# Products over block-diagonal matrices, divided in two along their zero blocks

## The chip, the cores and the metric

The kernel runs on the 8 cores of one Trainium2 chip, each core with one sequence of the batch, and no core talks to another. The metric is the device time of the slowest core, in microseconds. Each core has a tensor engine (PE, with its weight loads shown as PEld), a vector engine (DVE), a scalar engine (ACT), a general engine (POOL) and a sync engine (SP) that issues most transfers.

## What is computed

The input is 8 sequences of 1024 tokens with 128 channels. A feed-forward block, a mixer with a long convolution, and the same feed-forward block again are each added to the residual. Cut to what matters here:

```python
x = x + 0.5 * ffn(layernorm(x))
x = x + mixer(layernorm(x))
x = x + 0.5 * ffn(layernorm(x))

# in the mixer, for every channel: three projections with a short convolution, then
h = jnp.sum(residues[:, :, None] * jnp.exp(log_poles * t[None, None, :]), axis=1)   # 16 poles a channel
xv = x1 * v
yconv = irfft(rfft(xv, n=2 * L) * rfft(h, n=2 * L))[..., :L]                        # y = causal convolution of xv and h
y = (yconv + xv * D_skip[None, :, None]) * x2
```

## The kernel before

Each core keeps its 1024 tokens as 8 tiles of 128 and works in blocks of two tiles (256 tokens). In order: the first feed-forward block over 4 blocks, the mixer's projections over 4 blocks, the convolution over the whole sequence, the gated MLP of the mixer, and the second feed-forward block. Every engine has its own program, written out by hand, and the engines are tied by semaphores; an engine stops at a wait until the named count is reached, and everything behind the wait on that engine stops too.

The convolution uses that h is a sum of 16 decaying exponentials a channel. The sequence is cut into 32 chunks of 32 tokens. The partition axis of `xvT` holds 4 groups of 32 partitions ("quads"), one for the tokens of a chunk in each quarter of the channels, and the matrices are block diagonal over these quads:

- **State products (L499 to L505).** For each of 32 values of `n` a float32 product of `v_mat[:, n, :]` (128 rows, 64 columns: in quad q's 32 rows only the 16 columns of q are not zero) with `xvT[:, n, :]` (128 rows, 32 columns, one for each chunk). The result, 64 partitions by 32, goes to the lower or the upper half of the partitions (`h`) of `ps_state[g]`. In the trace one float32 product shows as two weight loads and two matmuls. Group g signals `state_mm`, on which DVE's `scan(g)` waits (L1046 to L1051): it carries the states from chunk to chunk.
- **T products (L512 to L515).** 96 float16 products on the whole array, for the part of the convolution inside a chunk. `xvT`, `t_mat` are split into a high and a low float16 part, so each needs three products.
- **Warming products (L519).** Four products of ones, behind the waits for the transfer of `q_mat` and for the second scan.
- **Products of the carried states (L520 to L530).** For each of 16 values of `m`, three part products and two halves `h`: `qm_parts[half, m, :, part]` (64 rows, 128 columns: quad q's 16 rows have only q's 32 columns not zero) with `rhs[half, before]` (64 rows, 31 columns), added to `ps_y[:, h * NM + m, 1:NC]`, 96 in all. The two halves use different rows of the array. The first 48 (g = 0) wait for `state_split` and `state_rest` 1, the other 48 for 2; these come from ACT (`state_split_hi`) and DVE (`state_lo_part`, L1053 to L1057). The last product signals `conv_mm`, for which DVE's `turn_y(0)` (L1067) waits; `gate_y`, `project_out` and all that follows hang on that.

The zero blocks are written as zeros, so that each product may run over all its rows and columns. ps_y lies in two banks of PSUM, one for each `h`; `ps_state[0]` and `ps_state[1]` lie in one bank each.

Of the kernel before, what the change touches and what calls it, by code (L numbers as in the profile page):

```python
# [11 lines left out]
P = 128  # L12
# [16 lines left out]
NC = L // C  # L29
# [3 lines left out]
NM = C // 2  # L33
HALF = QUADS * S
# [23 lines left out]
def macaron_core(nc, x, w1t, w2t, smalls, pole_rows, residue_rows, mix_w, mlp_w, out):  # L58
    with ExitStack() as ctx:
        def sb(name, shape, dt=F32):  # L60
            return ctx.enter_context(nc.sbuf_tensor(name, shape, dt))
# [41 lines left out]
        v_mat, q_mat, t_mat = sb("v_mat", [P, C, HALF]), sb("q_mat", [P, NM, P]), sb("t_mat", [P, C, P])  # L103
        decay, decay_c = sb("decay", [P, NM]), sb("decay_c", [P, NM, NC])

        def parts(t):
            return t.bitcast(F16).rearrange("p n (t h) -> p n t h", h=2)

        imp_parts = impulse[:, :].bitcast(F16).rearrange("p (t h) -> p t h", h=2)
        q_parts, qm_parts, tm_parts = parts(q_pairs[:, :, :]), parts(q_mat[:, :, :]), parts(t_mat[:, :, :])  # L110
# [16 lines left out]
        xvT, xvT_hi, xvT_lo = sb("xvT", [P, C, NC]), sb("xvT_hi", [P, C, NC], F16), sb("xvT_lo", [P, C, NC], F16)  # L127
# [8 lines left out]
        ps_y = ctx.enter_context(nc.psum_tensor("banks12", [P, C, NC], F32))  # L136
        bank = {n: ctx.enter_context(nc.psum_tensor(f"bank{n}", [P, 2, BT], F32)) for n in (0, 3, 4, 5, 6, 7)}
        ps_ffn1T, ps_mixT, ps_ffn2T, ps_zT = bank[0][:, 0, :], bank[7][:, 0, :], bank[7][:, 1, :], bank[7][:, 0, :]
        ps_state = [bank[n][:, 0, :] for n in (0, 7)]
# [130 lines left out]
        def interleaved(g):  # L270

            ms = range(g * NM // 2, (g + 1) * NM // 2)
            return [h * NM + m for m in ms for h in range(2)]
# [56 lines left out]
        def _(pe):  # L330
# [168 lines left out]
            for g in range(2):  # L499
                for n in interleaved(g):  # L500
                    h, m = divmod(n, NM)
                    k = m % (NM // 2) * NC
                    last = pe.matmul(ps_state[g][h * HALF:(h + 1) * HALF, k:k + NC], v_mat[:, n, :],  # L503
                                     xvT[:, n, :], start=True, stop=True, skip_group_check=True)
                last.then_inc(state_mm, 1)  # L505


# [4 lines left out]
            for n in range(C):  # L512
                for part, rhs in ((0, xvT_hi), (0, xvT_lo), (1, xvT_hi)):
                    pe.matmul(ps_y[:, n, :], tm_parts[:, n, :, part], rhs[:, n, :],  # L514
                              start=n % NM == 0 and part == 0 and rhs is xvT_hi, stop=False, skip_group_check=True)  # L515
# [4 lines left out]
            for g in range(2):  # L520
                pe.wait_ge(state_split, g + 1)
                pe.wait_ge(state_rest, g + 1)
                for m in range(g * NM // 2, (g + 1) * NM // 2):
                    before = slice(m * NC, (m + 1) * NC - 1)
                    for part, rhs in ((0, state_hi), (0, state_lo), (1, state_hi)):
                        for h in range(2):
                            half = slice(h * HALF, (h + 1) * HALF)
                            last = pe.matmul(ps_y[:, h * NM + m, 1:NC], qm_parts[half, m, :, part],
                                             rhs[half, before], start=False, stop=True, skip_group_check=True)
            last.then_inc(conv_mm, 1)  # L530

            def project_out(p):
# [846 lines left out]
```

## Time and profile before

| | |
|---|---|
| median of 3 runs | 84.05 us (83.7 to 84.55) |
| the profiled execution | 84.24 us |
| span of its slowest core, 5 | 82.5 us |
| spans of the 8 cores | 79.2 to 82.5 us |
| PE busy | 70.0 us (85%), 760 matmuls |
| weight loads busy | 58.4 us (71%), 760 loads |
| DVE busy | 66.5 us (81%) |
| ACT busy | 51.2 us (62%) |
| POOL busy | 40.4 us (49%) |

The profile is of one execution, on its slowest core unless a core is named, and times are from the first instruction of that core. Matmuls overlap, so the mean duration of one is longer than the distance between two. "Issue" is time in which an engine waited for nothing that the profile shows.

### The profile page before, as it was taken

To read this page: it belongs to the slowest core of one execution; us is meant where nothing else is said; L and a number is where in the kernel's file an instruction comes from. 1 tells how busy PE (TensorE), PEld (TensorE's weight loads), DVE (VectorE), ACT (ScalarE), POOL (GpSimd) and SP (SyncE) were. 2 spreads that over 40 slices of the span, in tenths; PEclk is the share of its full clock that TensorE was granted. 3 is DMA by queue.
4 is the path that set the end of the run, shared out by engine and by line. 5 is a ranking of instruction groups with operands and counts; after the bars stand their busy time and mean duration, and the time that the engine had idled before them with its cause. 6 is when DMAs were issued, how large, how long until landed. Compare 5 with 4: busy or idle time off the path is not lost.

```text
span 82.5 us, 2103 instructions; the slowest of 8 cores (79.2 to 82.5 us)
## 1 busy us (share of the span) xinstructions
PE 70.0 (85%) x760; PEld 58.4 (71%) x760; DVE 66.5 (81%) x213; ACT 51.2 (62%) x133; POOL 40.4 (49%) x62
## 2 busy tenths in 40 slices
PE   3872995599999999999699867959989999999960
PEld 2402663289997999799598735759979999679840
DVE  4953999999579998666999398789798988997770
ACT  3816591967287999964969512745360699858700
POOL 6661069857075558979700003690620305976800
PEclk9999999999999999999999999999999999999999
DMA  1379975500000000188121000000000000002203
GB/s 15 84 160 316 375 275 77 62 4 16 0 0 8 0 0 4 19 136 138 31 50 24 0 8 4 0 0 0 0 12 0 0 0 0 0 0 68 68 18 109
DMA packets 12678, 4.29 MB, mean 52 GB/s; under 512 B 10998, under 2 KB 11896, under 8 KB 12668
## 3 DMA queue, kind: packets, MB, share of 16 engines
q1 hardware_dynamic: 12660, 4.15, 20.8%
q8 instruction: 6, 0.10, 0.6%
q10 hardware_dynamic: 8, 0.01, 0.2%
q14 instruction: 4, 0.03, 0.2%
HBM read 3.07 MB, written 0.56 MB: 44 GB/s over the span
## 4 chain that ended last, share of the span: by engine, by line
PE 52%; DVE 22%; issue 10%; POOL 9%; ACT 4%; POOLq 0%; DVEq 0%; ACTq 0%
PE bank L383 10%; PE bank L576 4%; PE bank L334 3%; POOL rstd L1199 3%; PE banks L514 3%; PE bank L412 3%; PE bank L413 3%; PE bank L416 3%; PE banks L355 3%; POOL r_z L1199 3%; DVE bn L819 3%; PE bank L503 2%; PE banks L356 2%; DVE quad_of L966 2%; DVE h_lo L868 2%
## 5 line engine op out<-in xcount | busy, mean ns | idle before, releaser
L1199 POOL TENSOR_TENSOR rstd<-var,mhalf 128x2 f32<-128x2 f32 x12 | 9.2, 763 | 21.7 <-DVE var L833 15.8
L383 PE MATMUL bank<-w_wide,h 128*128 128x128 f32 x64 | 11.9, 315 | 0.0
L651 ACT ACTIVATE h<-banks,small_in 128x256 f32<-128x256 f32 x20 | 8.3, 481 | 3.0 <-PE banks L356 3.0
L383 PEld LDWEIGHTS bank<-w_wide,h 128*128 128x128 f32 x64 | 9.7, 218 | 0.1
L1199 POOL TENSOR_TENSOR r_z<-z_ss,mhalf 128x2 f32<-128x2 f32 x4 | 2.9, 714 | 13.3 <-DVE sq L1091 8.7
L779 ACT ACTIVATE g<-bank 112x256 f32<-112x256 f32 x12 | 4.6, 384 | 6.2 <-PE bank L564 5.5
L842 DVE TENSOR_SCALAR xn<-xres,mv,rstd 128x128 f32<-128x128 f32 x16 | 7.2, 491 | 1.2 <-POOL rstd L1199 0.8
L355 PE MATMUL banks<-xnT_hi,w 128*128 128x256 f16 x24 | 7.1, 325 | 1.1 <-DVE xnT_lo L858 1.0
L452 PE MATMUL bank<-ones_h 128*128 128x256 f16 x29 | 6.3, 362 | 1.3 <-DVE ones_h L959 1.3
L356 PE MATMUL banks<-xnT_lo,w 128*128 128x256 f16 x24 | 7.1, 323 | 0.0
L562 PE MATMUL bank<-zT_hi,l_hi 128*112 128x256 f16 x24 | 6.6, 274 | 0.0
L563 PE MATMUL bank<-zT_lo,l_hi 128*112 128x256 f16 x24 | 6.5, 272 | 0.0
L564 PE MATMUL bank<-zT_hi,l_lo 128*112 128x256 f16 x24 | 6.5, 272 | 0.0
L576 PE MATMUL bank<-mlpw,gg 112*128 112x128 f32 x48 | 6.1, 277 | 0.3 <-DVE gg L1114 0.3
L372 PE MATMUL bank<-w,h_hi 128*128 128x128 f16 x32 | 6.0, 227 | 0.5 <-DVE h_lo L868 0.4
L868 DVE TENSOR_TENSOR h_lo<-h,h_hi 128x256 f16<-128x256 f32 x9 | 5.8, 647 | 0.4 <-ACT h_hi L654 0.3
L576 PEld LDWEIGHTS bank<-mlpw,gg 112*128 112x128 f32 x48 | 5.7, 192 | 0.6 <-DVE gg L1114 0.6
L373 PE MATMUL bank<-w,h_lo 128*128 128x128 f16 x32 | 5.9, 225 | 0.0
L819 DVE BATCH_NORM_STATS2 bn<-xres 128x6 f32<-128x128 f32 x24 | 5.7, 278 | 0.2
L412 PE MATMUL bank<-xinT_hi,wk_hi 128*128 128x256 f16 (+1 forms) x24 | 5.4, 266 | 0.0
L413 PE MATMUL bank<-xinT_hi,wk_lo 128*128 128x256 f16 (+1 forms) x24 | 5.4, 265 | 0.0
L1114 DVE TENSOR_TENSOR gg<-bank,g 112x256 f32<-112x256 f32 x12 | 4.9, 418 | 0.6 <-ACT g L779 0.4
(171 smaller groups left out, 219.8 us busy)
## 6 DMA issues: line engine op xcount, KB each, us to landing
mlpw<-mlp_w SPq DMA_DIRECT2D x1, 592.0 KB, 7.8
mixw<-mix_w SPq DMA_DIRECT2D x1, 576.0 KB, 6.6
t_mat<-impulse_dram SPq DMA_DIRECT2D x4, 128.0 KB, 3.7
out<-xres SPq DMA_DIRECT2D x3, 128.0 KB, 2.1
xres<-x SPq DMA_DIRECT2D x2, 128.0 KB, 4.0
w_raw<-w1t SPq DMA_DIRECT2D x1, 256.0 KB, 5.3
w_raw<-w2t SPq DMA_DIRECT2D x1, 256.0 KB, 5.0
res_rows<-residue_rows SPq DMA_DIRECT2D x1, 256.0 KB, 5.2
```

The lines of the kernel that those rows point to most:

```text
L355: pe.matmul(o, w1[:, cut], xnT_hi[:, n % 2, :], start=True, stop=False)
L356: pe.matmul(o, w1[:, cut], xnT_lo[:, n % 2, :], start=False, stop=True).then_inc(up_done, 1)
L383: pe.matmul(o, h32[:, n % 2, f, cut], w2_wide[:, f - 1 if f else 0, :], start=False, stop=False)
L412: pe.matmul(o, wk_hi[:, k, wc], xinT_hi[:, at.start + k:at.stop + k], start=k == 0, stop=False)
L413: pe.matmul(o, wk_lo[:, k, wc], xinT_hi[:, at.start + k:at.stop + k], start=False, stop=False)
L562: pe.matmul(o, l12_hi[:, m, :], zT_hi[:, i % 2, :], start=True, stop=False)
L576: last = pe.matmul(o, gg[:, i, f, cut], l3[:, f, :], start=f == 0, stop=f == NG - 1)
L651: act.activation(h32[:, n % 2, f, :], ps, ACT.Gelu, bias=bias).then_inc(gelu_done, 1)
L819: last = dve.bn_stats(bn[:, which, t, :], xres[:, t, :])
L842: last = dve.tensor_scalar(dst[:, t, :], xres[:, tile, :], mv[:, which, tile, 0:1], rstd[:, which, tile:tile + 1], ALU.subtract, ALU.mult)
L868: dve.tensor_tensor(h_lo[:, n % 2, f, :], h32[:, n % 2, f, :], h_hi[:, n % 2, f, :], ALU.subtract)\
L1199: return pool.tensor_tensor(dst[:, at], src[:, at], mhalf[:, at], ALU.pow)
```

## The change

Each state product and each product of the carried states becomes two, one for the upper two quads and one for the lower two, with half the rows and half the columns; the blocks left out hold zeros. State products have 64 rows and 32 columns of weights, products of the carried states 32 rows and 64 columns. The four pieces of a pair of halves lie on four different parts of the array and follow each other in turn. Nothing else is changed: no wait, no transfer, no other engine.

```diff
                 for n in interleaved(g):
                     h, m = divmod(n, NM)
                     k = m % (NM // 2) * NC
-                    last = pe.matmul(ps_state[g][h * HALF:(h + 1) * HALF, k:k + NC], v_mat[:, n, :],
-                                     xvT[:, n, :], start=True, stop=True, skip_group_check=True)
+                    for r in range(2):
+                        rows, to = slice(r * P // 2, (r + 1) * P // 2), slice(r * HALF // 2, (r + 1) * HALF // 2)
+                        last = pe.matmul(ps_state[g][h * HALF + to.start:h * HALF + to.stop, k:k + NC],
+                                         v_mat[rows, n, to], xvT[rows, n, :], start=True, stop=True,
+                                         skip_group_check=True)
                 last.then_inc(state_mm, 1)
...
                     for part, rhs in ((0, state_hi), (0, state_lo), (1, state_hi)):
-                        for h in range(2):
-                            half = slice(h * HALF, (h + 1) * HALF)
-                            last = pe.matmul(ps_y[:, h * NM + m, 1:NC], qm_parts[half, m, :, part],
-                                             rhs[half, before], start=False, stop=True, skip_group_check=True)
+                        for h, r in ((0, 0), (0, 1), (1, 0), (1, 1)):
+                            rows = slice(h * HALF + r * HALF // 2, h * HALF + (r + 1) * HALF // 2)
+                            to = slice(r * P // 2, (r + 1) * P // 2)
+                            last = pe.matmul(ps_y[to, h * NM + m, 1:NC], qm_parts[rows, m, to, part],
+                                             rhs[rows, before], start=False, stop=True, skip_group_check=True)
             last.then_inc(conv_mm, 1)
```

## Rows read from the trace of the kernel before

**Rows 1.** Cores of the run: span, mean granted clock of PE.
```profile
core 0: 82.3 us, clock 0.959
core 1: 80.3 us, clock 1.000
...
core 5: 82.5 us, clock 1.000
```

**Rows 2.** Chain that ended last, core 5, 38 to 53: start, us, what.
```profile
40.26 2.06 PE bank L503 x64
42.32 2.50 PE banks L514 x96
44.82 0.46 PE bank L452 x4
45.28 0.70 PE banks L528 x48
...
46.00 0.34 PE banks L528 x14
46.34 0.23 issue
46.58 0.61 PE banks L528 x34
```

**Rows 3.** The same chain on core 2, 42 to 46.4.
```profile
43.02 0.70 PE banks L528 x48
...
43.74 0.34 PE banks L528 x14
44.08 1.55 issue
```

**Rows 4.** DMA queues, whole span: packets, MB, share of 16 engines.
```profile
q8 instruction: 6, 0.10, 0.6%
```

**Rows 5.** Packets starting in 24.95:75.12, 43.79:47.65 (core 5), 41.65:46.76 (core 2), 41.70:45.43 (core 6).
```profile
q8 instruction: 6, 0.10, 0.9%
...
q8 instruction: 2, 0.03, 4.3%
...
q8 instruction: 2, 0.03, 4.2%
...
q8 instruction: 2, 0.03, 3.7%
```

**Rows 6.** Two stretches of core 5: length, engines' busy us (instructions), clock, DMA share, GB/s.
```profile
24.96:75.11 50.15, 46.14 (x614) 41.02 (x613) 42.45 (x138) 33.94 (x94) 24.24 (x33) 1.00 0.11 18
45.20:45.82 0.62, 0.62 (x49) 0.61 (x48) 0.62 (x2) 0.62 (x3) 0.00 (x0) 1.00 0.00 0
```

**Rows 7.** Groups of instructions by shape, PE and PEld: busy us, mean ns, idle before.
```profile
L503 PE MATMUL bank<-xvT,v_mat 128*64 128x32 f32 x64 | 2.1, 223 | 0.7 <-DVE xvT L955 0.7
...
L562 PEld LDWEIGHTS bank<-zT_hi,l_hi 128*112 128x112 f16 x24 | 3.1, 130 | 0.2 <-DVE zT_lo L1109 0.2
...
L514 PEld LDWEIGHTS banks<-xvT_hi,t_mat 128*128 128x128 f16 x64 | 2.5, 96 | 0.0
```

**Rows 8.** Timeline of DVE, core 5: start, us, what.
```profile
43.86 0.68 DVE L1050 TENSOR_TENSOR_SCAN state<-decay_c,bank 128x256 f32<-128x256 f32 x1
...
45.44 0.42 DVE L1056 SCALAR_TENSOR_TENSOR state_lo<-state,state_hi 128x256 f16<-128x256 f32 x1
```

**Rows 9.** Waits of PE, core 0, 40 to 47: total us, times, longest.
```profile
PE bank L452 <- DMA q_mat<-q_pairs: 1.3, 1, 1.3
```

**Rows 10.** Stretches of core 0, then of core 2, columns as in rows 6.
```profile
46.70:53.30 6.60, 6.11 (x26) 4.89 (x25) 5.33 (x20) 1.47 (x8) 1.82 (x3) 0.50 0.00 1
...
45.20:48.50 3.30, 2.87 (x45) 2.22 (x44) 1.74 (x7) 0.24 (x2) 0.00 (x0) 0.50 0.02 5
```

**Rows 11.** Line L528 on core 0, then core 1: durations ns, first and last start us.
```profile
L528 PE MATMUL banks<-state_hi,q_mat x64: 172/173/187, 45.1 to 46.3; 64*128 64x31 f16 x64
...
L528 PE MATMUL banks<-state_hi,q_mat x64: 172/173/187, 43.1 to 44.8; 64*128 64x31 f16 x64
```

## The prediction, made before the changed kernel was run

> **What bounds the kernel now.** I read the cores first: the slowest, core 5, spans 82.5 us, core 0 82.3, core 1 80.3 [rows 1]. Then the chain that ended last, from 40 to 48 us [rows 2]: it lies wholly on PE, which does the 32 state products (64 float32 passes) in 2.06 us, the 96 T products in 2.50, four warming products in 0.46 and the 96 products of the carried states (L528) from 45.28 to 47.19, where DVE's first turn of y follows at once. So this stretch sets the end, and what L528 ends later, the kernel ends later.
>
> But the products of L528 aren't what fills that time. 48 pass in 0.62 us, 12.6 ns each [rows 6]; the chain shows 48, 14, then 0.23 us of "issue", then 34. PE stops after the 62nd of 96, in the middle of a row of products that have no wait between them. Core 2 stops at the same place, after 48 + 14, for 1.55 us [rows 3]. The same place on two cores at different moments, with nothing that the profile names as releaser: what is late is the code. The profile has a queue for it: six packets of kind "instruction", 0.10 MB, so 16 to 17 KB each [rows 4]. On core 5 one starts at 43.80 and the next at 47.64 [rows 5]; PE goes on at 46.58 [rows 2], 2.78 after the first one's start, and the next packet starts 1.06 after PE went on. On core 2 they start at 41.66 and 46.75 [rows 5], and PE goes on at 44.08 + 1.55 = 45.63 [rows 3], 3.97 after the start. Core 6 gives the shortest interval, 3.72 (41.70 to 45.42) [rows 5]. The first and the last of the six start at 24.96 and 75.11 [rows 5]; in these five blocks PE carried out 614 matmuls and 613 weight loads [rows 6], so a block is some 245 of these, and about 250 with the waits, which that count leaves out. My reading: code comes in blocks of 250 instructions, the fetch of a block starts when PE enters the block before it, and a block can't come more often than every 3.7 to 5.1 us. The T products take 26 ns for a load and a matmul (2.50 us by 96) [rows 2], 3.25 us a block: they run just at the rate at which code comes, and anything shorter outruns it.
>
> The Trainium skill, page "Runtime: NRT & Kernel Launch", section "Instruction fetch mechanics", has blocks of 16 KiB, 256 instructions, and calls the crossing mostly hidden. The size agrees with the packets [rows 4]; the "mostly hidden" doesn't hold here, where a crossing shows 0.23 and 1.55 us of bare issue [rows 2, 3]. By that rule nothing below would be lost to code, and the sum would be the first rival's.
>
> **The change, part by part.** *What is issued.* State products: 32 become 64, each two float32 passes as now (32 products are 64 rows [rows 7]), so 64 more loads and 64 more matmuls. L528: 96 become 192, 96 more of each. 320 more instructions, over one more block of code, all between 40 and 50 us. No wait, DMA, semaphore or other engine's instruction is moved; the last product still signals.
>
> *State products.* Now 32 ns a pass (2.06 by 64). Not in the trace: passes on 64 rows by 32 columns. Bounds: 8 ns, if four truly run abreast (a quarter of 32), and 32, if nothing runs abreast. I take 16: the nearest rows are L528 now, two halves of the rows side by side at 12.6 ns [rows 6], against 26 for a T product on the whole array [rows 2]; two row halves alternate here too. Then 128 by 16 = 2.05 us, as long as before. Were it shorter, little would follow: DVE's second scan ends at 44.54 (43.86 + 0.68) [rows 8], behind work that doesn't wait for PE, and the warming products wait for that, so L528 could come 0.3 us earlier at most (44.82 against 44.54).
>
> *L528's own rate.* Now 12.6 ns. Bounds: 6.3, if four tiles run abreast where two do, and 26, the T product's. I take 6.3: the four tiles all differ in their rows, as the two of now do, and those halve the 26 of the whole array. 192 by 6.3 = 1.2 us, as 96 by 12.6 now: no gain either way.
>
> On weight loads a rule speaks against the change: the Trainium skill, page "TensorEngine Tiling (Array Packing)", section "Tile-to-Partition Mapping", says that column tiling disables the fast weight load. The trace fits it as far as it goes: a load of 128 float16 columns shows 96 ns, one of only 112 columns 130, 34 more for fewer columns [rows 7]. By that rule L528's products would come towards the upper bound, and the sum would be the third rival's.
>
> *Code.* I count back from the stop. It lies 125 instructions behind L528's first (62 pairs and a wait). 128 more state instructions ahead of it move that block's edge to just ahead of L528's first product. The edge before lies 250 earlier: L528's lead of 3, 8 of warming and some 3 waits, 192 of T products, then about 50, or 25 pairs, before the end of the 128 state pairs, so at the 103rd. The next edge lies 250 behind the first: in L528 after about its 123rd of 192.
>
> Sum on core 5:
> - State products start at 40.26, as now. The 103rd pair: 40.26 + 103 x 0.016 = 41.9. The packet then starts some 0.6 later (now: the 36th T product is at 42.32 + 36 x 0.026 = 43.2, the packet at 43.80): 42.5. Its code is there 2.78 later, 45.3.
> - PE is ready for L528 at 40.26 + 2.05 + 2.50 + 0.46 = 45.3, so it starts as now (45.28).
> - The next packet starts 1.06 after that edge, 46.36; its code is there at 49.14.
> - Meanwhile 123 products by 6.3 ns end at 46.1, so PE stands for some 3 us. Then 69 x 6.3 ns = 0.43: the last at 49.57 instead of 47.19, 2.38 later.
> - The clock. After such stops now PE's clock falls: on core 0, where PE waited 1.3 us for the q_mat transfer [rows 9], and on core 2 after the 1.55 us stop, the granted clock is 0.50 (1.2 GHz) in 46.7 to 53.3 and in 45.2 to 48.5 [rows 10]. What that costs: from L528's last start [rows 11] to the span's end it is 82.3 - 46.3 = 36.0 on core 0, whose mean clock is 0.959, against 80.3 - 44.8 = 35.5 on core 1, at 1.000 [rows 1]. Core 5 has 1.000 now, so it has this 0.5 still to lose.
>
> 2.38 + 0.5 = 2.9 us. Core 0 comes to the same: L528 starts at 45.1 and stops at the same edge, 45.1 + 1.06 + 2.78 + 0.43 = 49.4 instead of 46.3, 82.3 + 3.1 = 85.4 against core 5's 82.5 + 2.9 = 85.4. The profiled execution took 84.24 (its span and 1.7 around it), 84.24 + 2.9 = 87.1; it stood 0.19 above the median of the runs, 84.05, so 86.9 is forecast. Its own bounds: state passes at 8 ns, core 6's interval, no loss of clock give a last product near 49.1, 85.8; core 2's 3.97 in place of 2.78 and a tail at 26 ns (69 x 0.026 = 1.8) give 45.3 + 1.06 + 3.97 + 1.8 = 52.1, 89.3.
>
> **Rivals.** *First, faster: code comes in time and four tiles take turns.* For: on core 0 L528 ran from 45.1 to 46.3 [rows 11], 96 x 12.6, without a stop. Against: the stops of cores 5 and 2. L528's second half can't start before DVE's second low part ends at 45.44 + 0.42 = 45.86 [rows 8]; then 96 by 6.3 = 0.6, the last at 46.6 instead of 47.19: 84.05 - 0.6 = 83.4. It decides if the code behind the 123rd product is there by about 46.4.
>
> The page "TensorEngine Tiling (Array Packing)" of the Trainium skill, section "Tiling Modes", lets tiles load and multiply independently of each other; this rival is that rule with nothing in its way.
>
> *Second: code in time, but PE issues at 12.6 ns at best.* L528's halves each take 96 x 12.6 = 1.2 us: 45.28 to 46.5, then to 47.7, 0.5 later: 84.6, within the measurement's reach of no change. For: no row shows products closer than 12.6 on average. Against: again the stops.
>
> *Third: the stop and slow loads together.* L528 at 26 ns: 123 products hide in the wait for code (45.3 + 3.2 = 48.5), the other 69 take 1.8 from 49.14, the last at 50.9: 3.75 later, with the clock 4.25: 88.3. For: the loads of 112 columns [rows 7].
>
> **How the numbers follow.** Forecast 0.70; first rival 0.06, second 0.06, third 0.18. About 1%, 0.84 us, is what a measurement can tell from no change. Slower by over 1%: the forecast, the third, and a little of the second: 0.89. Within 1%: most of the second and two thirds of the first: 0.09. Faster: 0.02. The range leaves out the first two and the far ends of the others: 85.3 to 88.7, the likeliest case's own being 85.8 to 88.2.
>
> **What would show it.** In the profile after: 128 matmul rows at the state products over some 2 us; L528 with 192 rows, stopped once, near its 123rd, for 2 to 3 us of "issue", on every core; a seventh instruction packet, and two of them some 3.8 us apart around that stop; a granted clock of 0.50 after it on cores that hold 1.00 now. I am wrong if L528 shows no stop, or if one lies in the state products or T products, or if the passes themselves are what fills the time.

## The result, and the profile after

The changed kernel takes 87.53 us, median of four runs (86.8 to 87.61), against 84.3 for the kernel before on the same chip (four runs); the ratio is 1.044, 95% interval 1.0385 to 1.0495. A kernel's executions fall into a faster and a slower state; the medians are of all of them, the ratios of the fast ones alone, so a ratio isn't always that of the two medians. The change makes it slower, by more than the 86.9 forecast and within the range of 85.3 to 88.7. The profiled execution took 86.8 us, the fastest of the four, with a span of 85.0 on core 2.

Three of the cores, which answer to [rows 1] (the other five span 82.6 to 84.7 us):

```profile
core 0: 82.6 us, clock 0.914
core 1: 84.4 us, clock 0.912
core 2: 85.0 us, clock 0.920
```

The chain on core 1 between 42 and 49 us (start, us, what), beside [rows 2, 3]. The carried products stand at L532 in the changed kernel:

```profile
39.83 2.86 DMA q_mat<-q_pairs
...
42.73 0.61 PE bank L452 x4
43.34 1.19 PE banks L532 x119
44.54 2.42 issue
46.96 1.08 PE banks L532 x50
```

There is one bare stop of 2.42 us. The chain leaves some of the products out of its counts, so here are the instructions of L532 alone on core 1, by stretches (length, PE busy us and count, PEld busy us and count, granted clock, DMA share, GB/s):

```profile
43.20:44.60 1.40, 1.26 (x126) 1.17 (x127) 1.00 0.06 12
44.60:46.90 2.30, 0.00 (x0) 0.00 (x0) 0.73 0.00 0
46.90:47.90 1.00, 0.94 (x66) 0.94 (x65) 0.50 0.00 0
```

126 products, a stop, 66 products. The 127th load has gone out and its product hasn't. All eight cores show the same 126 and 66, with a stop of 1.87 to 2.47 us between them. On core 1 the clock is 0.50 for the last 66. Core 6 has the longest stop and still the full clock behind it (rows of L532 as above):

```profile
43.60:46.00 2.40, 0.00 (x0) 0.00 (x0) 1.00 0.00 0
46.00:46.80 0.80, 0.71 (x66) 0.61 (x65) 1.00 0.00 0
```

There the last 66 keep PE busy for 0.71 us, on the other seven cores for 1.07 to 1.09.

The queue of code has a seventh packet, as against [rows 4], and three of its packets start within 7.9 us on core 1, at 40.11, 44.18 and 47.98. The first row below is the whole span, the others are packets that start in 40.10:44.19 and in 44.17:47.99:

```profile
q8 instruction: 7, 0.11, 0.6%
...
q8 instruction: 2, 0.03, 4.0%
...
q8 instruction: 2, 0.03, 4.3%
```

PE goes on at 46.96, 2.78 us after the packet of 44.18 began; it was 2.78 on core 5 before [rows 2, 5]. Over the eight cores it is 2.3 to 2.8.

By shape the groups answer to [rows 7]; the state products are at L505:

```profile
L505 PE MATMUL bank<-xvT,v_mat 64*32 64x32 f32 x128 | 1.6, 196 | 0.7 <-DVE xvT L959 0.7
...
L532 PEld LDWEIGHTS banks<-state_hi,q_mat 32*64 32x64 f16 x128 | 2.1, 121 | 0.2 <-issue 0.2
```

Line L532 on cores 0 and 1 (durations in ns: shortest, median, longest; first and last start in us) beside [rows 11], a load of core 1 with them:

```profile
L532 PE MATMUL banks<-state_hi,q_mat x128: 172/178/231, 42.2 to 46.4; 32*64 32x31 f16 x128
...
L532 PE MATMUL banks<-state_hi,q_mat x128: 171/178/231, 43.3 to 47.8; 32*64 32x31 f16 x128
...
L532 PEld LDWEIGHTS banks<-state_hi,q_mat x128: 101/108/152, 43.3 to 47.8; 32*64 32x64 f16 x128
```

And core 1's clock in a stretch behind it beside [rows 10], columns as in [rows 6]:

```profile
46.00:55.50 9.50, 8.05 (x96) 6.82 (x96) 6.15 (x21) 1.85 (x10) 2.45 (x4) 0.50 0.01 3
```

From the first to the last of the carried products it is now 4.2 us on core 0 and 4.5 on core 1, where it was 1.2 and 1.7. On core 1 the last product comes 3.0 us later than before (47.8 against 44.8), and what follows takes 84.4 - 47.8 = 36.6 instead of 35.5: 3.0 + 1.1 = 4.1, the whole of 84.4 - 80.3. Core 0 shows 0.3 in all: its state products began 1.5 us earlier in this execution (37.2 against 38.7), and in the execution before it stood 1.3 us for the transfer of `q_mat` [rows 9], where here it waited 0.4 for DVE's second scan. So whole spans of one core in two executions are no clean comparison. Counted from its first state product to its end, each of the eight cores takes longer than in the execution before, by 1.6 to 4.3 us (45.3 to 46.7 against 41.8 to 44.1).

### The profile page after: what moved, and what is told of

It reads as the page before. It is cut to its first block, busy times and chain, and to the rows that moved or that the text cites. A ratio compares the mean times of both kernels' runs of the same rounds, so it can differ in the third digit from the quotient of the medians.

```text
span 85.0 us, 2423 instructions; the slowest of 8 cores (82.6 to 85.0 us)
## 1 busy us (share of the span) xinstructions
PE 71.1 (84%) x920; PEld 60.2 (71%) x920; DVE 66.9 (79%) x213; ACT 50.9 (60%) x133; POOL 40.3 (47%) x62
## 4 chain that ended last, share of the span: by engine, by line
PE 36%; DVE 20%; issue 11%; ACT 9%; SPq 9%; POOL 7%; DMA 5%; POOLq 0%; DVEq 0%
SPq L320 6%; PE bank L383 5%; DMA q_mat<-q_pairs 5%; PE bank L544 5%; ACT t_mat L632 4%; PE bank L580 3%; DVE xn L846 3%; POOL rstd L1203 3%; SPq L314 3%; PE bank L334 3%; PE banks L532 3%; DVE bn L823 3%; PE bank L566 2%; PE bank L568 2%; PE bank L567 2%
## 5 line engine op out<-in xcount | busy, mean ns | idle before, releaser
L383 PE MATMUL bank<-w_wide,h 128*128 128x128 f32 x64 | 11.1, 300 | 0.0
L1203 POOL TENSOR_TENSOR r_z<-z_ss,mhalf 128x2 f32<-128x2 f32 x4 | 2.9, 714 | 17.2 <-DVE sq L1095 12.6
L383 PEld LDWEIGHTS bank<-w_wide,h 128*128 128x128 f32 x64 | 9.1, 205 | 0.1
L846 DVE TENSOR_SCALAR xn<-xres,mv,rstd 128x128 f32<-128x128 f32 x16 | 7.7, 524 | 1.2 <-POOL rstd L1203 0.8
L566 PE MATMUL bank<-zT_hi,l_hi 128*112 128x256 f16 x24 | 7.1, 294 | 0.0
L568 PE MATMUL bank<-zT_hi,l_lo 128*112 128x256 f16 x24 | 7.0, 291 | 0.0
L567 PE MATMUL bank<-zT_lo,l_hi 128*112 128x256 f16 x24 | 7.0, 291 | 0.0
L452 PEld LDWEIGHTS bank<-ones_h 128*128 128x128 f16 x29 | 3.6, 135 | 3.3 <-DVE ones_h L963 1.3
L768 ACT ACTIVATE sq<-y_sb 128x129 f32<-128x129 f32 x7 | 2.1, 305 | 6.0 <-DVE y_sb L1089 6.0
L1074 DVE STREAM_TRANSPOSE yT<-banks 128x256 f32<-128x256 f32 (+1 forms) x5 | 1.8, 383 | 4.7 <-PE banks L532 4.7
L872 DVE TENSOR_TENSOR h_lo<-h,h_hi 128x256 f16<-128x256 f32 x9 | 5.2, 576 | 0.4 <-ACT h_hi L658 0.3
```

The costliest lines, as they stand in the source:

```text
L383: pe.matmul(o, h32[:, n % 2, f, cut], w2_wide[:, f - 1 if f else 0, :], start=False, stop=False)
L452: pe.matmul(ps, ones_h[:, 0:P], ones_h[:], start=True, stop=True)
L566: pe.matmul(o, l12_hi[:, m, :], zT_hi[:, i % 2, :], start=True, stop=False)
L567: pe.matmul(o, l12_hi[:, m, :], zT_lo[:, i % 2, :], start=False, stop=False)
L568: last = pe.matmul(o, l12_lo[:, m, :], zT_hi[:, i % 2, :], start=False, stop=True)
L846: last = dve.tensor_scalar(dst[:, t, :], xres[:, tile, :], mv[:, which, tile, 0:1], rstd[:, which, tile:tile + 1], ALU.subtract, ALU.mult)
```

## The experiments

The theory to be tested: code comes in blocks of 256 instructions, about one in 3.8 us at best, and the 320 added instructions push a block's edge into the carried products. The rivals: the products cost by their number; the stop belongs to their shape or to their banks (the parts of PSUM that they write); the standing still is made good later, and the loss is something else.

**State products alone divided.** The edit of the change at the state products, without the one at the carried products:

```diff
-                    last = pe.matmul(ps_state[g][h * HALF:(h + 1) * HALF, k:k + NC], v_mat[:, n, :],
+                    for r in range(2):
...
+                                         v_mat[rows, n, to], xvT[rows, n, :], start=True, stop=True,
```

> Only the state products are divided (128 instructions more); the products of the carried states stay as before. Theory (code comes in blocks of some 250 instructions, at best one every 3.8 us): the block's edge that lay after the 62nd of 96 carried products moves to just ahead of the first one, the next edge lies some 60 instructions behind the last one, so there is no stop inside them on any core; the state passes take about 9 ns as in the changed kernel; time 83.3 to 84.3 us, 0.5 us either side of before or a little faster. Rival (the divided products cost by their number, code plays no part): 128 of the 320 added instructions, so 0.4 of the 3.4 us, about 85.5 us.

Ratio 0.9957 (0.9915 to 1.0). On none of the eight cores does PE stop for code inside the 96 carried products. The chain of core 5, where the carried products are L531:

```profile
42.55 0.70 PE banks L531 x48
43.25 0.02 issue
43.26 0.78 PE banks L531 x48
```

48 and 48, with no "issue" after 48 + 14. The rival had some 85.5 us, which the interval leaves out. So 128 of the 320 instructions cost nothing that shows, and the rival that prices by number falls. The edge was moved by 128 instructions, and the stop is gone.

**Carried products alone divided.** The other half of the change:

```diff
-                        for h in range(2):
-                            half = slice(h * HALF, (h + 1) * HALF)
...
+                        for h, r in ((0, 0), (0, 1), (1, 0), (1, 1)):
```

> Only the products of the carried states are divided (192 instructions more). Theory: two stops inside them, one after the 62nd product as before and one 256 instructions later, after about the 190th of 192; the second block comes some 3.8 us after the first, so the convolution ends about 3.3 us later than before and the time is 87.3 to 88.5 us, no better than the whole change though it adds fewer instructions. Rival (cost by number): 0.6 of the 3.4 us, about 86.2 us, and no second stop.

87.48 us, ratio 1.0377 (1.0284 to 1.0469): nearly the whole loss with 192 instead of 320 added instructions. The chain of core 4, where the carried products are L529:

```profile
42.59 0.61 PE banks L529 x61
43.20 0.75 issue
43.95 1.21 PE banks L529 x122
45.16 2.62 issue
47.78 0.23 PE banks L529 x2
```

and the instructions of L529 there by stretches, since the chain leaves some out:

```profile
42.40:43.25 0.85, 0.68 (x63) 0.58 (x63) 1.00 0.00 0
43.90:45.20 1.30, 1.21 (x127) 1.12 (x128) 1.00 0.06 13
...
47.70:48.00 0.30, 0.22 (x2) 0.12 (x1) 0.50 0.00 0
```

Two stops here, after the 63rd and after the 190th, and for the sake of the last two products of 192 PE stands 2.62 us. The second block arrives 47.78 - 43.95 = 3.83 us after the first. The second stop shows on all eight cores, for 1.80 to 2.70 us; the first, which was expected too, only on cores 0, 3 and 4 (0.17 to 0.75 us), so on the others its code was there in time. A shape or a bank can't tell the last two products from the 127 before them.

**The edge moved.** The changed kernel with 40 small products added where PE waits at the start:

```diff
             keep_warm(ps_x2, 8)
+            for _ in range(40):
+                pe.matmul(ps_x2[:, 0:1], ones_h[:, 0:P], ones_h[:, 0:1], start=True, stop=True)
```

> The changed kernel with 40 products of one column each, 80 instructions, added among the first warming products, where PE waits anyway. Theory: every edge moves 80 instructions ahead, so the stop in the carried products moves from after the 126th to after the 86th on every core, and the time stays within 0.7 us of the changed kernel's. Rival (the stop belongs to the products themselves, to their parts of the array or their banks): it stays after the 126th.

87.13 us (86.94 to 87.62). The chain of core 7, L519 the T products, L534 the carried products:

```profile
41.26 1.61 PE banks L519 x60
42.88 1.12 issue
43.99 1.07 PE banks L519 x36
...
47.07 0.68 issue
```

and the instructions of L534 there by stretches:

```profile
45.60:47.00 1.40, 1.29 (x87) 1.25 (x87) 0.50 0.00 0
...
47.70:49.40 1.70, 1.62 (x105) 1.51 (x105) 0.50 0.05 10
```

The stop left the 126th product and stands after the 87th, 39 earlier, on all eight cores, so it belongs to the place in the code and not to the products. I had not expected the other one, after the 60th T product and on all eight cores too: 80 instructions earlier, the edge that had lain just ahead of the carried products lies inside the T products, and its block wasn't there yet. Moving the edges shifted the wait and didn't remove it: the two rows show 1.12 + 0.68 = 1.8 us of bare issue here and up to 3.4 on core 3, where the changed kernel had one stop of 1.87 to 2.47.

**A wait in place of the products.** The kernel before, with no product added; PE waits between the halves of the carried products for three more copies of ACT:

```diff
             for g in range(2):
+                if g == 1:
+                    pe.wait_ge(held, 1)
                 pe.wait_ge(state_split, g + 1)
...
             input_norm(range(2 * T4, TILES))
+            for j in range(3):
+                last = act.activation(idle_out[:, j, :], x2_raw[:, 0:512], ACT.Copy)
+            last.then_inc(held, 1)
```

> The kernel before, with no added product: PE alone waits between the two halves of the carried products until ACT has done three more copies (0.8 us each) behind its last normalisation of the input, where ACT stands idle. On a core like 5 of the profile before, the second half begins near 49.0 us instead of 46.0. Theory (the standing still is the whole loss, with the lower clock after it): 85.3 to 86.8 us, granted clock 0.50 after the wait on most cores. Rival (the stop is paid for later by slack, and the loss came from the divided products): within 0.5 us of before.

86.36 us, ratio 1.0192 (1.0121 to 1.0263). The chain of core 0, then the stretch of core 0 behind it (columns as in [rows 6]):

```profile
44.72 1.54 ACT u_sb L749 x4
46.26 1.57 ACT idle_out L763 x3
...
47.87 0.77 PE banks L532 x48
```

```profile
49.00:52.00 3.00, 2.50 (x11) 1.49 (x10) 2.43 (x10) 0.40 (x2) 0.47 (x1) 0.50 0.00 0
```

Standing still is enough for a loss: the interval lies above 1, so later slack doesn't pay it back, and on core 0 the clock is 0.50 behind it too. The loss is less than the change's, and why isn't shown in full. The wait ends when ACT is done, so a core that begins its carried products late stands less: 1.3 and 0.6 us on cores 4 and 7, 2.2 on the other six. And on cores 1, 2, 5, 6 and 7 the clock is 1.00 again from 50 us on, earlier than on any core after the change.

**The supply of code by itself.** The kernel before with 512 products in the new form at PE's end:

```diff
+            for _ in range(128):
+                for h, r in ((0, 0), (0, 1), (1, 0), (1, 1)):
...
+                    pe.matmul(bank[5 + h][to, 0, 0:NC - 1], qm_parts[rows, 0, to, 0], state_hi[rows, 0:NC - 1],
+                              start=True, stop=True, skip_group_check=True)
```

> The kernel before, with 512 more products at PE's very end, in the form of the divided carried products (32 rows, 64 columns, 31 columns moved, four parts of the array in turn, no wait between them); their results are not used. Theory: the stream runs at about 8 ns a product inside a block and stops every 128 products; from one block's edge to the next it takes 3.7 to 4.0 us, so 512 products take some 12 us and the time is 93 to 96 us. Rival (code comes as fast as PE takes it): 512 x 8 ns = 4.1 us without stops, of which the last additions and the output hide half: about 86 us.

One execution, 93.61 us. The products of the added line on core 5 in one stretch, columns as for L532 above, and the chain there:

```profile
81.40:82.60 1.20, 1.20 (x128) 1.10 (x128) 1.00 0.05 14
```

```profile
79.00 2.37 issue
81.37 1.23 PE bank L621 x123
82.60 2.23 issue
84.83 1.90 PE bank L621 x66
86.72 1.56 issue
88.28 0.88 PE bank L621 x29
```

Between the first two stops lie exactly 128 products (the stretch above), a load and a matmul each: 256 instructions. From one arrival to the next it is 84.83 - 81.37 = 3.46 and 88.28 - 84.83 = 3.45 us, somewhat less than the 3.7 to 4.0 expected; over the eight cores it is 3.45 to 4.01, twelve of the sixteen intervals at 3.45 or 3.46. In the second experiment it was 3.83 on core 4 and 3.55 on core 0. The clock was 0.50 behind the second stop (84.8 to 86.8), where the 128 products took 1.90 us instead of 1.20, and the interval didn't change with it.

**The better half again, and with the warming products ahead of the transfer's wait.**

> The kernel with the state products alone divided, once more: ratio 0.990 to 1.000 to before. Theory: the stop after the 62nd carried product is gone, which shortens the cores that had it; cores that wait for the transfer of q_mat gain nothing, so the slowest core gains little. Rival (the gain was chance): ratio 1.00.

```diff
-            pe.wait_ge(q_placed, 16 * 2 * QUADS)
             pe.wait_ge(scanned, 2)
             keep_warm(ps_warm, 4)
+            pe.wait_ge(q_placed, 16 * 2 * QUADS)
```

> State products alone divided, and the four warming products put ahead of the wait for the transfer of q_mat instead of behind it. Theory: on cores where that transfer lands last, the carried products begin up to 0.45 us sooner, the time is 0.2 to 0.45 us below the kernel with the state products alone divided. Rival (the products then meet a PE that stood still just before, at the lower clock): no gain, or 0.3 us lost.

State products alone divided: 0.9969 (0.9899 to 1.0038). Here too the 96 carried products pass without a stop for code, but on core 3 the state passes have one of 0.6 us, at the edge before, after the 101st of 128:

```profile
38.40:39.45 1.05, 0.98 (x101) 0.99 (x101) 1.00 0.29 44
...
40.15:40.70 0.55, 0.44 (x27) 0.33 (x27) 1.00 0.26 46
```

So this half isn't free of the limit either; on this core the landing of `q_mat`, for which PE waits 1.6 us behind the T products, hides it. With the warming products first: 83.7 us, 0.9942 (0.989 to 0.9995). On core 2 of the latter the carried products follow the landing at once:

```profile
41.15 3.59 DMA q_mat<-q_pairs
...
44.79 1.39 PE banks L531 x96
```

This version is the fastest here, 0.6% below the kernel before, and its interval ends just short of 1. What the reordering adds to the divided state products, 0.2 to 0.45 us by its own forecast, isn't settled, since the two intervals overlap.

## Why the prediction came out

- **The stop.** Forecast after about the 123rd of 192 carried products, on every core, from counting instructions back from the 62nd. It stands after the 126th, on every core. The 3 products are the 250 instructions that I took for a block, where the stream of the fifth experiment shows 256. The page "Runtime: NRT & Kernel Launch" of the Trainium skill, section "Instruction fetch mechanics", gives 256, and that agrees; the "mostly hidden" of that section of the Trainium skill doesn't hold here, in a stretch whose instructions take 4 to 13 ns each and whose crossing shows 1.87 to 2.47 us of issue.
- **Its length: too long.** Some 3 us were forecast, 2.42 us show on core 1 and 1.87 to 2.47 on the eight. The 2.78 from packet to PE was right on core 1 and the long end of the eight (2.3 to 2.8). The products ahead of the stop took longer than forecast (1.1 us for 126 where 0.8 was taken for 123), and so less of the wait was left.
- **State passes: missed.** I took 16 ns each and "as long as before". On core 1 the 128 passes show 1.39 us of PE time (the last one's own 0.2 included), so some 9 ns, against 29 to 32 before. Four pieces of the array do run abreast, near the lower bound of 8. That put the end of the T products 0.7 us ahead, and little came of it, as the step said, though only in part for its reason: behind them PE waited 0.5 to 1.4 us for the landing of `q_mat` on cores 1 to 5 and 0.3 to 0.6 for DVE's second scan on cores 0, 6 and 7.

The page "TensorEngine Tiling (Array Packing)" of the Trainium skill, section "Tiling Modes", has the tiles load and multiply independently, and the state passes agree with it (9 ns against the 8 of four abreast).

- **Carried products' rate: missed by a third.** 6.3 ns were taken. The first 126 on core 1 take (1.26 - 0.18) / 125 = 8.6 ns with the short pause between the halves in it, 12.6 ns before for a product with twice the rows and twice the columns of weights. By an estimate from these, 192 would take 192 x 8.6 = 1.65 us even with all code at hand, where 96 took 1.2: the division of these products would be a loss of some 0.4 us on its own, which no run shows by itself. Behind the stop the forecast had 0.43 for the last 69; the 66 took some 0.9 us on core 1 at the lower clock, and 0.53 on core 6 at the full one (0.71 without the last one's own 0.18). A load of 64 columns shows a median of 108 ns (its mean of 121 holds both clocks), one of 128 showed 96 [rows 7]; that is the direction of the third rival, but far from its 26 ns a product.
- **The clock: right in kind, its size uneven.** 0.5 us was priced for a core that held 1.00 here before. Of the four such cores, 1, 4 and 5 took 1.1, 1.1 and 0.8 us longer from their last carried product to the end, and core 6 no longer than before, although its clock fell too (0.58 in 47 to 55 us). Core 1's was 0.50 from 46.0 to 55.5, a longer stretch than core 0 had before [rows 10]. That the clock alone makes these differences isn't shown.
- **The sum.** 2.9 us were forecast; the medians differ by 3.2, and the ratio stands for 0.044 x 84.05 = 3.7. From the first to the last carried product the forecast has 4.3 us (45.3 to 49.57) and the eight cores show 4.0 to 4.5, but in part by luck: a stop taken too long and products taken too fast offset each other. Two slips stand in the sum itself. The 2.38 sets a last start (49.57) against a last end (47.19), which makes it some 0.2 too small. And its own bounds, 85.8 and 89.3, don't follow from 84.05 and their last products (49.1; 52.1 with the 0.5 of the clock), which give 86.0 and 89.5.
- **The rivals.** The first (code in time) falls by the stop on all eight cores and by the second experiment; the second (12.6 ns at best) by 8.6; the third (26 ns) by the same number.

How much of the loss is the stop, the clock and the slower products was read from single executions; no run separates the three.

## What to carry to other kernels

Before you divide a product, count the instructions of the whole stretch around it: in a stretch of short products PE runs through a block of 256 instructions in 1.1 us (at 8.6 ns a load and matmul) to 3.3 (at 26), an estimate from these rates, and code here came one block in 3.45 to 4 us. A stop that shows as bare "issue" at the same instruction on several cores, with a packet of the instruction queue 2.3 to 2.8 us before PE goes on (3.97 once, in the kernel before [rows 3, 5]), is code that is late. Fewer instructions in that stretch avoid it; moving the edge helps only if the block then has time to come. Divide where the pieces really run abreast and the added instructions don't push an edge into the path; check both, since here one half of the change cost nothing that could be measured and the other cost 3.8%.

## What was not expected

- Dividing made float32 passes more than three times faster each (9 ns against 29 to 32), but the float16 products, from 64 rows and 128 columns to 32 and 64, only 1.5 times (8.6 against 12.6), so twice as many of the latter take longer.
- Moving the code by 80 instructions made two stops out of one, of 1.8 us together on core 7, and left the time as it was.
- The supply of code is hardly faster in the bare stream at the end (3.45 to 4.01 us a block) than in the convolution, where the two blocks of the second experiment came 3.55 to 3.83 us apart on the three cores with two stops. What else uses the DMA engines was not varied.
